# A decoder layer's cross-attention gating: VectorE alone, one chunk and four sequences per instruction

## What was changed

GpSimd gates nothing any more. VectorE gates one chunk of 128 places of all four sequences in each instruction: 2 times 15 instructions a group on VectorE with twice the elements each, where there were 2 times 15 on VectorE and 2 times 15 on GpSimd. The mix keeps its 8 reductions a group. Both chunks use one buffer `gated`, which lies in the memory of the kv products; in the tail chunk 1 uses the memory of the inputs and of qk instead. The pieces get other stages; the kv products of the next group wait for all eight mixes (before: six). In the tail, TensorE's sums of sequences 1 and 3 start when both chunks are gated, and come ahead of the transposes of sequences 0 and 2.

```diff
@@ -67,11 +67,10 @@
                       (11, 0): ("ln3", 0), (11, 1): ("lin", 0), (12, 0): ("ln3", 1), (12, 1): ("lin", 1)}}
 
 
-    MIX_EARLY = {5: [("gate", 0, 0), ("gate", 0, 1)], 6: [("mix", 0, 0)], 7: [("mix", 0, 1)], 8: [("gate", 2, 2)],
-                 9: [("mix", 2, 1)], 10: [("mix", 3, 1)]}
-    MIX_LATE = {5: [("gate", 0, 2)], 6: [("mix", 1, 0), ("mix", 1, 1)], 7: [("gate", 2, 0), ("gate", 2, 1)],
-                8: [("mix", 2, 0)], 9: [("mix", 3, 0)]}
-    GATE_POOL = {6: [(1, 0), (1, 1)], 7: [(1, 2)], 8: [(3, 0)], 9: [(3, 1), (3, 2)]}
+    MIX_EARLY = {5: [("gate", 0, 0)], 6: [("gate", 0, 2)], 7: [("mix", 0, 2), ("mix", 0, 3)], 8: [("gate", 1, 1)],
+                 9: [("mix", 1, 0), ("mix", 1, 1)]}
+    MIX_LATE = {5: [("gate", 0, 1)], 6: [("mix", 0, 0), ("mix", 0, 1)], 7: [("gate", 1, 0)], 8: [("gate", 1, 2)],
+                9: [("mix", 1, 2), ("mix", 1, 3)]}
 
     def bank_turn(kind, g, use):
 
@@ -132,19 +132,17 @@
         vals_lo = sb("vals_lo", [TOK], FR)
 
         ctx_T = sb("ctx_T", [KC, CH, NB, CI])
-        kv_mem = sb("kv_mem", [2 * KC * QH * NB * TRI])
-        kv = kv_mem[:, :].rearrange("p (r c h b t) -> p r c h b t", r=2, c=KC, h=QH, b=NB)
+        KV, PRODUCTS = 2 * KC * QH * NB * TRI, CH * NB * CI * CI
+        pool_mem = sb("pool_mem", [KV + 4 * KC * 2 * HD])
+        kv_mem = pool_mem[:, 0:KV]
+        kv = kv_mem.rearrange("p (r c h b t) -> p r c h b t", r=2, c=KC, h=QH, b=NB)
         conv = sb("conv", [KC, CH, NB, TRI])
 
 
         def as_gated(flat):
-            return flat.rearrange("p (n j i) -> p n j i", j=CI, i=CI)
-        gated0 = as_gated(kv_mem[:, 0:KC * CH * CI * CI])
-        gated1 = sb("gated1", [KC * CH, CI, CI])
-
-        gated2 = as_gated(inputs[:, :, :, :].rearrange("p r b n -> p (r b n)"))
-        GATED = {"middle": [gated0, gated1, gated0, gated1], "last": [gated0, gated1, gated0, gated1],
-                 "after": [gated0, gated1, gated0, gated2]}
+            return flat.rearrange("p (b h j i) -> p b h j i", b=NB, j=CI, i=CI)
+        gated = as_gated(pool_mem[:, 0:PRODUCTS])
+        GATED = {"middle": [gated, gated], "last": [gated, gated], "after": [gated, as_gated(arena[:, :])]}
 
         x2 = sb("x2", [NB, DM])
 
@@ -221,19 +219,19 @@
             if not isinstance(count, int) or count > 0:
                 eng.wait_ge(signal, count)
 
-        def gate_part(eng, kind, b, part):
-
-            pc = conv[:, :, :, b].rearrange("p c h t -> p (c h) t")
-            qc = ln2_T[:, :, :, b].rearrange("p c h i -> p (c h) i")
-            o = GATED[kind][b]
+        def gate_part(kind, c, part):
+
+            pc = conv[:, c].rearrange("p h b t -> p b h t")
+            qc = ln2_T[:, c].rearrange("p h b i -> p b h i")
+            o = GATED[kind][c]
             if part < 2:
                 for i in (range(3), range(3, CI))[part]:
-                    last = eng.tensor_tensor(o[:, :, i:CI, i], pc[:, :, OFF[i]:OFF[i] + CI - i],
-                                             qc[:, :, i:i + 1].to_broadcast([P, KC * CH, CI - i]), ALU.mult)
+                    last = nc.vector.tensor_tensor(o[:, :, :, i:CI, i], pc[:, :, :, OFF[i]:OFF[i] + CI - i],
+                                                   qc[:, :, :, i:i + 1].to_broadcast([P, NB, CH, CI - i]), ALU.mult)
             else:
                 for j in range(CI - 1):
-                    last = eng.tensor_tensor(o[:, :, j, j + 1:CI], pc[:, :, OFF[j] + 1:OFF[j] + CI - j],
-                                             qc[:, :, j + 1:CI], ALU.mult)
+                    last = nc.vector.tensor_tensor(o[:, :, :, j, j + 1:CI], pc[:, :, :, OFF[j] + 1:OFF[j] + CI - j],
+                                                   qc[:, :, :, j + 1:CI], ALU.mult)
             return last
 
         x_dram = x.rearrange("(g b) s d -> g s b d", b=NB)
@@ -352,7 +350,7 @@
                 if q < 2:
                     pool.wait_ge(x_read, bank_turn(kind, g, ("ctx", 1)))
                     if q == 0 and kind != "first":
-                        pool.wait_ge(mix_ready, 8 * (g - 1) + 6)
+                        pool.wait_ge(mix_ready, 8 * g)
                 else:
                     use = ("conv", QH * (q - 1) - 1)
                     late = kind == "last" and use in LATE.values()
@@ -364,16 +362,6 @@
                     last = nc.gpsimd.tensor_tensor(o, k_i.to_broadcast([P, KC, QH * NB, CI - i]), k_j, ALU.mult)
                 last.then_inc(kv_ready, 1)
 
-            def gate(kind, g, b, part):
-
-                if part == 0:
-                    pool.wait_ge(x_read, bank_turn(kind, g, ("ln2", b // 2)))
-                    if b == 3 and kind != "after":
-                        pool.wait_ge(mix_ready, 8 * (g - 1) + 3)
-                last = gate_part(nc.gpsimd, kind, b, part)
-                if part == 2:
-                    last.then_inc(gated_ready[1], 1)
-
             def add_bias(kind, g, s):
 
                 if s == 0:
@@ -405,8 +393,6 @@
                     if t >= HEADS and not last:
                         split_head(g + 1, t - HEADS)
                     if kind != "first":
-                        for q, part in GATE_POOL.get(t, ()):
-                            gate(kind, g, q, part)
                         if t == 12:
                             for s in range(2):
                                 power(2, g - 1, s)
@@ -613,22 +598,25 @@
                 nc.vector.tensor_tensor(vals_lo[:, :], v_sb[:, h % VBUF], vals_hi[:, :].bitcast(F32),
                                         ALU.subtract).then_inc(vals_lo_ready, 1)
 
-            def gate(kind, g, b, part):
+            def gate(kind, g, c, part):
 
                 if part == 0:
-                    dve.wait_ge(x_read, bank_turn(kind, g, ("ln2", b // 2)))
-                    if b == 2:
-                        dve.wait_ge(mix_ready, 8 * (g - 1) + (2 if kind == "after" else 4))
-                last = gate_part(nc.vector, kind, b, part)
+                    for n in range(2):
+                        dve.wait_ge(x_read, bank_turn(kind, g, ("ln2", n)))
+                    if kind == "after" and c == 1:
+                        dve.wait_ge(scores_done, g * HEADS)
+                    elif c == 1:
+                        dve.wait_ge(mix_ready, 8 * (g - 1) + 4)
+                last = gate_part(kind, c, part)
                 if part == 2:
-                    last.then_inc(gated_ready[0], 1)
-
-            def mix(kind, g, b, c):
-
-                dve.wait_ge(gated_ready[b % 2], 2 * (g - 1) + b // 2 + 1)
+                    last.then_inc(gated_ready, 1)
+
+            def mix(kind, g, c, b):
+
+                dve.wait_ge(gated_ready, 2 * (g - 1) + c + 1)
+                products = GATED[kind][c][:, b]
                 nc.vector.tensor_reduce(out=ln[:, b, c * P:(c + 1) * P].rearrange("p (h j) -> p h j", h=CH),
-                                        in_=GATED[kind][b][:, c * CH:(c + 1) * CH], op=ALU.add,
-                                        axis=AX.X).then_inc(mix_ready, 1)
+                                        in_=products, op=ALU.add, axis=AX.X).then_inc(mix_ready, 1)
 
             def mixing_piece(kind, g, piece):
                 what, b, part = piece
@@ -771,8 +759,8 @@
                     x2_moments(g - 1, s)
                 ln_normalise(1, g - 1, x2, 0)
                 ln_normalise(1, g - 1, x2, 1)
-                for piece in [("gate", 0, 0), ("gate", 0, 1), ("gate", 0, 2), ("mix", 0, 0), ("mix", 0, 1),
-                              ("gate", 2, 0), ("gate", 2, 1), ("gate", 2, 2), ("mix", 2, 0), ("mix", 2, 1)]:
+                for piece in [("gate", 0, 0), ("gate", 0, 1), ("gate", 0, 2), ("gate", 1, 0), ("gate", 1, 1),
+                              ("gate", 1, 2), ("mix", 0, 0), ("mix", 1, 0), ("mix", 0, 2), ("mix", 1, 2)]:
                     mixing_piece("after", g, piece)
                 read_bank("after", g, (10, 0))
                 x3_moments("after", g, 0)
@@ -907,16 +895,14 @@
             def back_and_sum(g, s):
 
 
+                pe.wait_ge(gated_ready, 2 * g)
+                for c in range(KC):
+                    products = GATED["after"][c][:, 2 * s + 1].rearrange("p h j i -> p (h j) i")
+                    for i in range(CI):
+                        nc.tensor.matmul(bank_x[:, DM + c * P:DM + (c + 1) * P], products[:, :, i], ident[:, :],
+                                         start=i == 0, stop=i == CI - 1)
                 pe.wait_ge(mix_ready, 8 * (g - 1) + 2 * (s + 1))
-                back_to_tokens([2 * s])
-                pe.wait_ge(gated_ready[1], 2 * (g - 1) + s + 1)
-                products = GATED["after"][2 * s + 1].rearrange("p n j i -> p (n j) i")
-                for c in range(KC):
-                    for i in range(CI):
-                        last = nc.tensor.matmul(bank_x[:, DM + c * P:DM + (c + 1) * P],
-                                                products[:, c * P:(c + 1) * P, i], ident[:, :],
```

(15 more changed lines are left out.)

## What the kernel has to compute

```python
x = x + _L0_attn_ref(_layernorm(x), w_qkv, w_o)
x = x + _L0_xattn_ref(ctx, ctx, _layernorm(x), ssm_kernel, D, 8)   # k = v = ctx, q = layernorm(x)
x = x + _L0_ffn_ref(_layernorm(x), weight, bias)

# in _L0_xattn_ref: 16 heads h, 8 rows i and j in each, l the 256 places of the last axis
kv  = jnp.einsum('bhil,bhjl->bijhl', k_, v_)
out = causal_convolution(kv, ssm_kernel) + kv * D     # by FFT in the reference
out = jnp.einsum('bijhl,bhil->bjhl', out, q_)         # the gating: multiply by q, sum over i
```

## Where the time went without the edit

| | before |
|---|---|
| time, median of 3 runs | 622.2 us |
| span of the profiled execution (its own time was not recorded) | 620.2 us |
| PE busy, share of the span | 558.5 us, 90% |
| DVE busy | 432.9 us, 70% |
| POOL busy | 328.6 us, 53% |
| ACT busy | 318.8 us, 51% |
| chain that ended last | PE 59%, DVE 28%, ACT 7%, issue 4% |

### Its profile

One profiled execution on the slowest core, in us unless ns is written; L12 is line 12 of the kernel. 1 busy time (PEld: TensorE's weight loads), 2 busy tenths in 40 slices (PEclk: granted clock), 3 DMA queues, 4 the chain that ended last, 5 costly groups with the idle time before them and its releaser, 6 DMA issues.

```text
span 620.2 us, 10103 instructions
## 1 busy us (share of the span) xinstructions
PE 558.5 (90%) x3272; PEld 490.6 (79%) x3272; DVE 432.9 (70%) x789; ACT 318.8 (51%) x954; POOL 328.6 (53%) x420
## 2 busy tenths in 40 slices
PE   3999999999969799999987799999996889998294
PEld 2788889998858688898877689898886778887194
DVE  5476564665788876666789985666689986645974
ACT  3567665565555456456544465655644356554100
POOL 4433675534475487453466685653456864802841
PEclk9999999999998999999998999999997989999677
DMA  8485321012102010032102100140111100100000
GB/s 261 148 231 186 103 69 34 1 53 69 43 26 60 26 35 20 17 119 61 38 19 67 34 17 18 33 118 21 33 35 34 32 20 18 53 34 1 0 1 34
DMA packets 50501, 34.47 MB, mean 56 GB/s; under 512 B 2816, under 2 KB 50336, under 8 KB 50336
## 3 DMA queue, kind: packets, MB, share of 16 engines
q1 hardware_dynamic: 50464, 34.00, 18.3%
HBM read 31.87 MB, written 4.22 MB: 58 GB/s over the span
## 4 chain that ended last, share of the span: by engine, by line
PE 59%; DVE 28%; ACT 7%; issue 4%; POOL 1%; DMA 0%; DVEq 0%; ACTq 0%
PE bank_s L856 7%; DVE kv_mem L231 5%; PE bank_o L809 4%; DVE kv_mem L235 4%; PE bank_o L811 4%; PE bank_o L810 4%; DVE vals_lo L613 3%; PE bank_v L809 3%; PE bank_v L810 3%; PE bank_q L809 3%; PE bank_v L811 3%; PE bank_q L811 3%; PE bank_q L810 3%; PE bank_k L811 3%; PE bank_k L809 3%
## 5 line engine op out<-in xcount | busy, mean ns | idle before, releaser
L457 ACT ACTIVATE probs<-bank_s,neg_max 128x128 f32<-128x128 f32 x256 | 90.6, 367 | 131.8 <-DVE neg_max L585 131.8
L339 POOL TENSOR_TENSOR w_hi<-w_raw,zero 128x512 fp32r<-128x512 f32 x64 | 73.5, 1148 | 97.2 <-PE bank_k L811 97.2
L809 PE MATMUL bank_o<-wo_hi,vals_hi 128*128 128x256 f32 x256 | 76.8, 300 | 25.1 <-DVE vals_lo L613 25.1
L342 POOL TENSOR_TENSOR w_lo<-w_raw,w_hi 128x512 fp32r<-128x512 f32 x64 | 94.9, 1483 | 5.0
L601 DVE TENSOR_TENSOR probs_lo<-probs,probs_hi 128x512 fp32r<-128x512 f32 x64 | 60.3, 942 | 40.8 <-ACT probs_hi L465 40.4
L364 POOL TENSOR_TENSOR kv_mem<-ctx_T 128x256 f32<-128x256 f32 (+7 forms) x128 | 61.1, 512 | 52.2 <-PE bank_x L930 28.0
L585 DVE TENSOR_REDUCE neg_max<-bank_s 128x4 f32<-128x512 f32 x64 | 44.0, 688 | 55.3 <-PE bank_s L856 55.1
L613 DVE TENSOR_TENSOR vals_lo<-v_sb,vals_hi 128x512 fp32r<-128x512 f32 x64 | 48.9, 764 | 40.7 <-ACT vals_hi L475 40.7
L809 PEld LDWEIGHTS bank_o<-wo_hi,vals_hi 128*128 128x128 f32 x256 | 50.2, 196 | 31.3 <-DVE vals_lo L613 30.1
L811 PE MATMUL bank_o<-wo_hi,vals_lo 128*128 128x256 f32 x256 | 74.0, 289 | 0.0
L810 PE MATMUL bank_o<-wo_lo,vals_hi 128*128 128x256 f32 x256 | 73.8, 288 | 0.0
(11 more groups left out here) (110 smaller groups left out, 1444.8 us busy)
## 6 DMA issues: line engine op xcount, KB each, us to landing
w_raw<-in_L_attn_w_qkv SPq DMA_DIRECT2D x128, 128.0 KB, 2.3
inputs<-in_x SPq DMA_DIRECT2D x8, 256.0 KB, 3.4
gated<-in_L_attn_w_qkv SPq DMA_DIRECT2D x8, 256.0 KB, 3.6
gated<-in_L_attn_w_o SPq DMA_DIRECT2D x8, 256.0 KB, 4.2
inputs<-in_ctx SPq DMA_DIRECT2D x4, 512.0 KB, 3.6
x<-in_x SPq DMA_DIRECT2D x4, 512.0 KB, 4.5
toeplitz_rows<-padded_kernel SPq DMA_DIRECT2D x1, 2048.0 KB, 12.7
toeplitz<-toeplitz_rows SPq DMA_DIRECT2D x1, 2048.0 KB, 8.0
```

The lines of the kernel that those rows point to most:

```text
L339: nc.gpsimd.tensor_tensor(hi, raw, zero[:, :].to_broadcast([P, 2 * KC * HD]), ALU.add).then_inc(w_hi_ready, 1)
L342: nc.gpsimd.tensor_tensor(lo, raw, hi.bitcast(F32), ALU.subtract).then_inc(w_ready, 1)
L457: last = nc.scalar.activation(probs[:, b], bank_s[:, b * SEQ:(b + 1) * SEQ], ACT.Exp, bias=neg_max[:, h % 2, b:b + 1], accum_out=row_sum[: ...
L809: nc.tensor.matmul(out_, a_hi, b_hi, start=start, stop=False)
```

## Timing with the edit

The kernel now needs 2.5% more time.

The changed kernel takes 637.53 us, the median of 4 runs (637.0 to 638.63), against 622.34 us for the kernel before in the same comparison: 15.2 us more, ratio 1.0251 with a 95% interval of 1.0229 to 1.0273. The profiled execution took 637.0 us itself, and its span is 635.1 us.

The account below looks back on a forecast made before the run. TensorE was taken to set the pace outside the gating stages and to wait for VectorE in them. A net gain of 4 us in each of three groups, 12 in all, with the tail about even, gave 611 us, range 600 to 622.

Parts of the forecast that it names:

- What VectorE's gating costs alone: Gating without GpSimd: a chunk of four sequences about 5.7 us, two chunks 11.4, against some 14.6 for two contended gatings.
- The first wait, 4.7 us, should go: Gating stages: TensorE's longest wait, for `vals_lo` behind VectorE's gating, disappears as the work ahead shrinks from 7.8 to about 3 us.
- The other waits for `vals_lo`: Later gating stages: perhaps half of TensorE's remaining waits for VectorE stay, as VectorE still has as much work as TensorE.
- Some 2 us later: The kv products, waiting for all eight mixes, start some 2 us later and may hold the first convolution and weight split.
- 4 us net gained a group: Each of three groups gains 4 us after costs are given back, 12 us in all.
- starts where it did, within 1 us: Tail: TensorE's first sum starts after both chunks, near 589.5 us; its second sum starts as before, within 1 us.
- The way to slower that I thought strongest: Strided products cost nearly 4.3 us even alone, gating 25 to 30 us a group, time about 650 us; slower 0.13.

## Review

### Why the prediction was wrong

I forecast 611 us, with a range of 600 to 622, and 82% for faster; the kernel takes 637.5 us.

**The main cause.** The schedule that came with the change, and not VectorE's doubled gating, cost the time. With the first quarter of the kv products behind six mixes again, the last mix back in stage 10, the tail's first sum begun chunk by chunk, and the gating left on VectorE alone, the kernel takes 622.1 us, level with before (ratio 1.0007, 0.9992 to 1.0022). The larger part, 11.8 of 15.4 us, lies in stages 9 to 11 of three groups: GpSimd may make the next kv products only after all eight mixes, as the gated products now cover that memory, and four of the eight, 4.7 us of VectorE, are crowded into stage 9. The rest is the tail. Level is not 11 us ahead, though: the gain that I forecast is missing even then, and the next two paragraphs say what the traces show of that.

**What VectorE's gating costs alone: mis-sized, 13.4 us for 11.4.** I read the 4.3 us that VectorE's eight instructions for i <= j took beside GpSimd as the two engines' work in turn, and put VectorE's part for a chunk at 5.7 us. The rows fit that reading: a chunk now takes 6.8 us for two sequences' worth of work, and VectorE and GpSimd together had taken 7.8 us for two sequences. But the part for i <= j was priced like a plain product. Alone in the tail, a 512-element instruction of it takes 1.07 to 1.08 us against 0.69 us for a plain one; over sizes of 64 to 512 elements it grows by 1.82 us per 1000 elements, and the mirror, which writes runs, by 0.91 to 0.94. What differs from the mirror is that it writes every eighth element and repeats q. The plain product that divides the attention weights repeats an input too (`row_inv`, over 128 places) at 0.69 us, which points to the writing; no run changed either alone. In the first group, where the weight split runs beside part of it, the gating of both chunks takes 15.4 us. The Trainium skill, page "VectorE: DVE Perf Modes", section "The TRN2 errata — SBUF-src ops pay a fixed extra latency per instruction", gives (N+151)/0.96 ns for an fp32 `tensor_tensor` addition of N elements, 691 ns for 512. The trace agrees for the plain products, at 0.69 us, and not for these strided ones, where the measurement decides.

**"The first wait, 4.7 us, should go": it fell to 3.5 us.** What stands ahead of `vals_lo`, the low part of the attention values, in stage 5 fell from 7.8 to 5.5 us where I had about 3, and `vals_lo` itself took 1.75 us instead of 0.81, since GpSimd, free of gating, now split weights just then. The passage from stage 5 to 6, between VectorE's reciprocals of the two, gained 0.8 us a group. The other waits for `vals_lo`, of which I expected half to go, grew from 11.0 to 13.1 us. The contention did not leave with the gating; it moved to other instructions. The mixes show none: in the tail before, two of them took 2.35 us beside GpSimd's gating, and 2.35 us with GpSimd idle. The Trainium skill, page "SBUF — State Buffer", section "Who interferes with whom", says that a VectorE instruction with two SBUF inputs contends with a GpSimd instruction that reads SBUF, and that a reduction does not; both halves agree with these rows.

**"Some 2 us later", and 4 us net gained a group: the step that failed most.** In place of 4 us gained, the three groups lost 3.2, 5.5 and 2.7 us. I had named the late kv products as a cost and netted them against a gain from the other waits. They started 3.2 us later in the first group's times and 4.1 us against where that group's stage 5 stood. TensorE waited 2.2 to 2.3 us a group for them, 6.8 in all, and the passage from stage 10 to 11 took 7.9 us more over three groups, which also holds what follows: in the second group TensorE, behind waits of 1.4 and 2.2 us, was granted a clock of 0.50 between 371 and 373 us, the lower of its two levels (1.2 GHz and not 2.4), where it had been 1.00 between 356 and 376 us before; in the other two groups it stayed at 1.00 behind waits as long. With the wait alone put back the kernel took 631.8 us. I had not counted at all that four mixes in stage 9 stand ahead of `vals_lo` at stage 10. TensorE now waits 1.3 to 1.4 us for it there in every group, where it had not waited. The passage from stage 9 to 10 took 8.5 us in every group, where it had taken 6.7 us in two of them and 8.2 in the third. With one mix moved to stage 10 as well, the kernel took 625.8 us, 6.1 us less; the passage had cost 3.9 us in the changed kernel. Part of this cost showed only once the wait for the products was gone: then the weight split came earlier and fell on `vals_lo`, and TensorE waited 2.0 to 2.1 us for it. That a late start of the products is costly by itself, the kernel before shows: with only that wait changed it took 642.4 us, 19.9 us more.

**The tail's second sum, which "starts where it did, within 1 us": the tail lost 4.5 us.** Of them, 2.9 us come before the first read of the bank. Before, TensorE's sum of sequence 1 ran beside VectorE's second gating; now it waits for both chunks, 13.4 us, and then 8 us of sum and transposes stand in the open. Letting it begin with chunk 0 took 3.4 us off the tail in the trace, and 2.5 us off the time. The other 1.5 us is the wait for both halves of the normalised input. I had seen that the sum would stand behind both chunks, but my 11.4 us made it come out even.

**What held.** VectorE's doubled gating does not overload it: its busy time went from 432.9 to 435.2 us. The way to slower that I thought strongest, gating at 25 to 30 us a group, did not come: it is 15.4 us in the first group, against 14.6.

### What to carry to other kernels

When work moves from one engine to another, list what waits for its last piece, and what stands behind each piece in the new engine's order; a forecast from busy time alone misses both, and here both cost more than the 0.8 us a group that the move gained at the first gating. Two waits one behind the other can hide each other: undoing the first here gave 5.7 us and left a second worth 6.1. And where a shared buffer grows, look at which part of it the next user needs first: here six of eight mixes were enough for the first quarter.

### What the runs showed of the hardware

Two engines gave no more than one: VectorE and GpSimd side by side took 7.8 us for two sequences (the first gating in the tail before), and VectorE alone takes 6.8 us for the same number of products, in half as many instructions as the two had together. And a product that writes every eighth element and repeats an input costs 1.82 us per 1000 elements on VectorE (64 to 512 elements, alone in the tail), about twice the 0.91 to 0.94 of the product that writes runs. `vals_lo`, a subtraction of 512 elements, took 1.75 us beside GpSimd's weight split and 0.68 us without it, and two mixes, which are reductions, took 2.35 us either way.
